# Edge scan of a graph recommender: bit values on ScalarE, 32-unit loop bodies, and a hop's sums in VectorE's unit

## The chip, the cores and the metric

One Trainium2 chip, all 8 cores, one launch. Each core computes 128 of the 1024 results and shares nothing with the others. The metric is the device time of the slowest core in microseconds (us). Times in texts and rows are us unless marked ns.

## What is computed

A graph of 37,500 nodes (12,500 users, 25,000 items) has 375,000 random weighted edges. Three rounds of propagation are averaged, and each (user, item) pair of the batch is scored by a dot product, to which a small low-rank term is added:

```python
all_emb = jnp.concatenate([user_emb, item_emb], axis=0)
acc = all_emb
e = all_emb
for _ in range(3):
    e = segment_sum(vals[:, None] * e[cols], rows, num_segments=37500)
    acc = acc + e
light = acc / 4
user_lm = 0.1 * ((phi3 @ phi4)[:, :1000] @ user_lm_T) + 0.9 * (phi2[:, :1000] @ user_lm_T)
y = 0.5 * sum(light[:12500][users] * light[12500:][items], axis=1) + sum(user_lm[users] * item_lm[items], axis=1)
```

The embeddings have 64 columns. `rows` and `cols` are the two ends of the edges.

## The kernel before

**Backwards from the batch.** A core never propagates all nodes. It starts at the batch nodes of its 128 pairs (called ends, at most 64 in a group; here all cores have one group) and asks three times which edges lead into the nodes wanted so far. Level 0 finds the edges whose row is an end. Level 1 finds the edges whose row is a source of level 0, level 2 those whose row is a source of level 1. The last level has the most edges and needs only their weighted sum.

**Layout.** The edges stand as 128 partitions x 2944 columns, as do all flat arrays (`word`, `keys`, `bit_mask`, `field(n)`).

**Start.** SP loads rows, columns and weights. VectorE and ScalarE split every row number into low digit, word number and bit, and write tables to HBM (L623 to L637). ScalarE then has nothing until the sets of level 0.

**Level 0.** VectorE compares all rows with one end at a time (L1344, 38 of them in a loop on each core), PE adds them up (L905). Then edges are picked: VectorE takes the eight largest keys of each partition (L1114), POOL fetches their records by indirect DMA (L525), and VectorE enters them in lists.

**Passes.** For levels 1 and 2, `pass_over` tests all edges against a bitmap of the wanted nodes. It runs over 46 chunks of 4 units, so 184 units of 2048 edges. For a unit SP broadcasts the low digits (L422) and word numbers (L426). ScalarE (`make_steps`, L700) or VectorE (`spread_low`, L1069 to L1072) makes step functions of the low digits; `VECTOR_UNITS` says which units are VectorE's (18 of 48). PE turns them into bitmap words (`words_of_low`, L822), three units ahead and in four banks; VectorE keeps those of the right word number (`mask_words`, L1083); PE transposes and sums them (`own_words`, L834); and once a chunk VectorE stores the result (`keep_words`, L1088). All engines run these units in bodies of `BODY_UNITS` = 48. The first body of pass 1 is written out, its other two are a loop, and 10 chunks stand behind as a tail. In pass 2 all three bodies are the loop. At the end of a pass `word` is combined with `bit_mask`, the bit value of each edge's row.

**Sets.** The edges picked at one level must be carried to their sources: sets of 4 x 128 edges go through a chain of four engines.

- ScalarE stages a set: copies of its rows, columns and weights (L642, L644), and four diagonals (L646).
- PE spreads the columns over the partitions (`spread_cols`, L789). VectorE (`carry`, L1153 to L1165) compares every column with every other (`sel`) and counts earlier duplicates (`earlier`), so that a duplicate goes to a trash row. It multiplies the gathered rows by the weights.
- PE sums duplicates and ends (`sum_cols`, L797 and L799), and ScalarE takes the sums (`take_sums`, L653 and L654).
- POOL (`add_sums`) adds them into HBM by four scatter-adds one after the other (L501), with the gathers of the other half of a turn between them (L483 and L485).

Two sets are a turn. Level 0's turns all run in pass 1 after chunk 3, where every engine stops its units until they are done (a point carry). Level 1's turns run in pass 2: the first three bodies carry two sets each, in the units `HOP_UNITS` = (11, 35) of the body; what is left is a point carry in the tail. There VectorE's `carry` stands in the hop unit, PE's sums three units later, and ScalarE's `take_sums` seven units later. A level's turns are at least `LEAST_ROUNDS`. At the end of a point carry PE waits until POOL is done with the level.

**Bits.** POOL makes the bit values in `bits_of_rows` (seven whole-array operations, L576 to L586) once level 0's sets are done, and then its iota for the next picks (L596). ScalarE converts them at the end of pass 1 (L757). The last level needs the raw rows again, which SP loads for it.

**Last level.** After pass 2 the found edges are closed up, and POOL gathers embeddings and weights for each (L535 and L537, 296 of each), with ScalarE scaling and PE summing behind it.

The order of work on each engine is the order of the program text; nothing schedules it. Each semaphore wait (L393) stands in `take`.

## Time and profile before

| | us |
|---|---|
| median of 3 runs (1911.18 to 1930.12) | 1920.35 |
| the profiled execution, its own time | 1910.83 |
| its span, core 0 | 1909.1 |
| the other cores' spans | 1729.7 to 1898.5 |
| PE / VectorE / ScalarE / POOL busy on core 0 | 537.1 / 899.9 / 612.5 / 907.3 |

On core 0 the stages are: start and level 0's comparisons to about 105, picks to 158.5, pass 1 from 158.5 to 492.2 (with level 0's sets to 234.5 and the bits to 292), picks of level 1 to 608.8, pass 2 to 951.4, last level to 1909.1. A mean over the span says little here, since each stage has another bound. The views to read are therefore the busy times of these stretches, and the timeline at the places where one engine keeps another waiting.

### The profile page before, as it was taken

To read this page: it belongs to the slowest core of one execution; us is meant where nothing else is said; L and a number is where in the kernel's file an instruction comes from. 1 tells how busy PE (TensorE), PEld (TensorE's weight loads), DVE (VectorE), ACT (ScalarE), POOL (GpSimd) and SP (SyncE) were. 2 spreads that over 40 slices of the span, in tenths; PEclk is the share of its full clock that TensorE was granted. 3 is DMA by queue.
4 is the path that set the end of the run, shared out by engine and by line. 5 is a ranking of instruction groups with operands and counts; after the bars stand their busy time and mean duration, and the time that the engine had idled before them with its cause. 6 is when DMAs were issued, how large, how long until landed. Compare 5 with 4: busy or idle time off the path is not lost. (4 is left out here: it accounts for less than half of the span.)

```text
span 1909.1 us, 17817 instructions; the slowest of 8 cores (1729.7 to 1909.1 us)
## 1 busy us (share of the span) xinstructions
PE 537.1 (28%) x4098; PEld 266.4 (14%) x4098; DVE 899.9 (47%) x1769; ACT 612.5 (32%) x794; POOL 907.3 (48%) x837
## 2 busy tenths in 40 slices
PE   1924205656212455664320010101101101111111
PEld 0301102222000222322120000001001000000001
DVE  5676299989895678685577079610000000000000
ACT  5005216989202687686300111111111111111111
POOL 0033591000362333344202688767667666767664
PEclk9965555555555555555555555555555555555555
DMA  7975206989301577675230100211111111111110
GB/s 251 348 203 115 35 28 203 279 247 270 111 1 29 156 226 215 203 221 125 64 86 8 23 18 17 71 23 24 22 22 26 23 22 23 25 21 26 21 23 16
DMA packets 110644, 184.71 MB, mean 97 GB/s; under 512 B 29357, under 2 KB 76717, under 8 KB 97645
## 3 DMA queue, kind: packets, MB, share of 16 engines
q1 hardware_dynamic: 79853, 157.05, 26.9%
q0 software_dynamic: 30288, 24.66, 8.6%
q10 hardware_dynamic: 432, 2.26, 0.3%
q14 instruction: 52, 0.43, 0.1%
q8 instruction: 19, 0.31, 0.1%
HBM read 155.70 MB, written 28.18 MB: 96 GB/s over the span
## 5 line engine op out<-in xcount | busy, mean ns | idle before, releaser
L700 ACT ACTIVATE work<-lists,step_bias 128x2048 f16<-128x2048 uint8 x230 | 439.0, 1989 | 133.7 <-ACTq L393 126.8
L535 POOL DMA_INDIRECT work<-emb,last_idx x296 | 297.5, 1005 | 246.4 <-POOLq L393 156.2
L537 POOL DMA_INDIRECT work<-weights,last_idx x296 | 299.5, 1012 | 90.2 <-issue 74.7
L1083 DVE SCALAR_TENSOR_TENSOR work<-work,digits,psum 128x512 f16<-128x512 uint8 x368 | 264.7, 739 | 135.4 <-DVEq L393 118.5
L842 PE MATMUL psum<-work 128*64 128x64 f32 x592 | 98.3, 321 | 812.9 <-issue 609.7
L684 ACT ACTIVATE work<-work,last_cvr 128x64 f32<-128x64 f32 x296 | 86.9, 340 | 715.7 <-ACTq L393 380.9
L822 PE MATMUL psum<-work,step_map 128*32 128x512 f16 x1472 | 226.4, 601 | 107.4 <-PEq L393 91.4
L1457 DVE TENSOR_TENSOR light<-light,psum 64x256 f32<-64x256 f32 x1 | 0.4, 414 | 536.8 <-DVEq L393 536.8
L525 POOL DMA_INDIRECT found<-edge_records,at_i x72 | 77.2, 1072 | 310.5 <-POOLq L393 291.3
L842 PEld LDWEIGHTS psum<-work 128*64 128x64 f32 x592 | 74.3, 216 | 837.1 <-issue 837.1
L501 POOL DMA_INDIRECT weights<-hop_work,dst x40 | 65.7, 1643 | 191.9 <-POOLq L393 144.2
L834 PE MATMUL psum<-select,work 128*128 128x4 f16 x1472 | 95.8, 170 | 210.5 <-PEq L393 203.2
L834 PEld LDWEIGHTS psum<-select,work 128*128 128x128 f16 x1472 | 69.0, 106 | 378.9 <-issue 378.9
L1070 DVE TENSOR_SCALAR work<-lists,lane_high 128x1024 f16<-128x1024 int16 x138 | 87.6, 635 | 0.9 <-issue 0.9
L1072 DVE TENSOR_SCALAR work<-work,lane 128x1024 f16<-128x1024 int16 x138 | 82.1, 595 | 0.0
L1069 DVE TENSOR_SCALAR work<-lists 128x1024 int16<-128x1024 int16 x138 | 76.3, 553 | 1.7 <-DVEq L393 1.4
L642 ACT ACTIVATE rcv<-lists 128x12 f32 (+1 forms) x14 | 2.8, 203 | 227.9 <-ACTq L393 227.9
L485 POOL DMA_INDIRECT hop_work<-emb,rc_i x56 | 57.4, 1024 | 19.5 <-issue 15.8
L822 PEld LDWEIGHTS psum<-work,step_map 128*32 128x32 f16 x1472 | 46.5, 101 | 125.5 <-issue 119.3
L1268 DVE TENSOR_REDUCE rounds_f<-psum 1x1 f32<-1x128 f32 x3 | 0.8, 279 | 130.1 <-DVEq L393 85.9
L483 POOL DMA_INDIRECT hop_work<-weights,rc_i x40 | 40.2, 1004 | 42.9 <-POOLq L393 31.0
L905 PE MATMUL psum<-hop_work,ident_h 128*128 128x512 f16 x228 | 53.6, 382 | 17.6 <-PEq L393 16.1
(265 smaller groups left out, 809.5 us busy)
## 6 DMA issues: line engine op xcount, KB each, us to landing
lists<-row_low_digits SPq DMA_DIRECT2D x92, 1024.0 KB
work<-row_words SPq DMA_DIRECT2D x368, 64.0 KB
weights<-zeros SPq DMA_DIRECT2D x72, 256.0 KB, 10.4
work<-emb,last_idx POOLq DMA_INDIRECT x296
work<-weights,last_idx POOLq DMA_INDIRECT x296
edge_records<-lists SPq DMA_DIRECT2D x1, 4416.0 KB, 16.1
lists<-rows SPq DMA_DIRECT2D x2, 1472.0 KB, 12.9
lists<-vals SPq DMA_DIRECT2D x2, 1472.0 KB, 20.3
```

The lines of the kernel that those rows point to most:

```text
L525: pool.indirect_dma_start(found[:, b, j, :], None, recs_dram, bass.IndirectOffsetOnAxis(at_i[:, b, j:j + 1], 0)).then_inc(s_found[b], 16)
L535: pool.indirect_dma_start(last_source[:, t, j, :], None, emb, bass.IndirectOffsetOnAxis(last_col(t, j), 0)).then_inc(s_last_got[t], 16)
L537: pool.indirect_dma_start(last_weight[:, t, j, :], None, weights[1], bass.IndirectOffsetOnAxis(last_row(t, j), 0)).then_inc(s_last_got[t], 16)
L684: last = act.activation(last_scaled[:, t, j, :], last_source[:, t, j, :], ACT.Copy, scale=last_v(t, j))
L700: act.activation(steps[:, b, :].rearrange("p (a s k) -> p a s k", s=2, k=64), low[:, h, u * UNIT:(u + 1) * UNIT].rearrange("p (a k s) -> p ...
L822: last = pe.matmul(map_bank[i % MAP_BANKS][r * WORD_LANES:(r + 1) * WORD_LANES, :], step_map[:, :], spread[:, b, r * RUN:(r + 1) * RUN], s ...
L834: last = pe.matmul(word_bank[h % 2][:, at:at + RUNS], masked[:, i % 2, c * P:(c + 1) * P], select[:, 0 if i in VECTOR_UNITS else 1, :], st ...
L842: last = pe.matmul(out_sums, last_weight[:, t, j, :], last_scaled[:, t, j, :], start=False, stop=False, skip_group_check=True)
L1069: dve.tensor_scalar(even_digits[:, b, :], pairs, P - 1, None, ALU.bitwise_and).then_inc(s_even_digits, 1)
L1070: dve.tensor_scalar(apart[:, :, 1, :], pairs.rearrange("p (a k) -> p a k", k=64), lane_high[:, 0:1], 0.5, ALU.is_ge, ALU.subtract)
L1072: dve.tensor_scalar(apart[:, :, 0, :], even_digits[:, b, :].rearrange("p (a k) -> p a k", k=64), lane[:, 0:1], 0.5, ALU.is_ge, ALU.subtrac ...
L1083: dve.scalar_tensor_tensor(masked[:, i % 2, :], word_of[:, h, u * RUN:(u + 1) * RUN], digits[:, 0:1], map_bank[i % MAP_BANKS][:, :], ALU.i ...
```

## The change

It has five parts.

1. **Bits.** `bits_of_rows` is gone from POOL. ScalarE computes the bit values at the start, behind its last DMA (L637), with one `tensor_tensor` by POOL among them. It stores them in HBM (`bits_dram`, 736 KB), and VectorE waits for that store ahead of its first picks. The last level loads the bits in place of the raw rows.
2. **Bodies.** `BODY_UNITS` is 32 in place of 48: five bodies in place of three, 6 tail chunks in place of 10. The first body is written out in both passes, the other four are the loop. Pass 2 carries sets in the four looped bodies (`HOP_UNITS` = (7, 23)), so eight sets in place of six, and level 1 has at least 5 turns in place of 4. Core 0 had 4 (40 scatter-adds at L501, 8 of them for level 0's one turn), core 7 had 5.
3. **Split.** VectorE makes the steps of 12 of 32 units in pass 1 (the same share as before) and of 10 of 32 in pass 2.
4. **Duplicate count.** In `carry` the product and the reduction over 128 x 512 become four instructions of 128 x 128 that compare, multiply and sum.
5. **Sums.** PE's `sum_cols` and `spread_cols` stand in the hop unit itself, in place of three units later.

```diff
-BODY_UNITS = 48
-VECTOR_UNITS = (0, 3, 6, 8, 11, 14, 16, 19, 22, 24, 27, 30, 32, 35, 38, 40, 43, 46)
+BODY_UNITS = 32
+VECTOR_UNITS = (None, (0, 3, 5, 8, 11, 13, 16, 19, 21, 24, 27, 29), (0, 3, 6, 9, 13, 16, 19, 22, 25, 29))
-HOP_UNITS = (11, 35)
+HOP_UNITS = (7, 23)
-    LEAST_ROUNDS = (1, BODIES + 1, MAIN + 1, 2)
+    LEAST_ROUNDS = (1, BODIES, MAIN + 1, 2)
...
                 take(sp, s_reload, 1)
+                sp.wait_ge(s_bits, 17)
...
-                sp.dma_start(raw_rows, rows).then_inc(s_reloaded, 16)
+                sp.dma_start(bit_mask[:, :], bits_dram).then_inc(s_reloaded, 16)
...
-            def bits_of_rows():
-                step(pool.tensor_scalar(bucket, raw_rows, P / 2 - 0.25, 1.0 / P, ALU.subtract, ALU.mult))
-                whole(bucket)
...
-            pool.wait_ge(s_rows_raw, 16)
+            pool.wait_ge(s_tens, 1)
+            pool.tensor_tensor(bucket, bucket, tens, ALU.add).then_inc(s_bucket, 1)
...
-                    if level == 0:
-                        bits_of_rows()
...
+            def whole(x):
+                step(act.activation(x, x, ACT.Copy, bias=float(3 << 22)))
+                step(act.activation(x, x, ACT.Copy, bias=-float(3 << 22)))
+
+            step(act.activation(bucket, raw_rows, ACT.Copy, scale=1.0 / P, bias=0.25 / P - 0.5))
+            whole(bucket)
+            step(act.activation(tens, bucket, ACT.Copy, scale=1.0 / BITS, bias=0.25 / BITS - 0.5))
+            whole(tens)
+            act.activation(tens, tens, ACT.Copy, scale=-float(BITS)).then_inc(s_tens, 1)
+            take(act, s_bucket, 1)
+            step(act.activation(bucket.bitcast(i32), bucket, ACT.Copy, scale=float(1 << 23), bias=float(127 << 23)))
+            act.activation(bit_mask[:, :], bucket, ACT.Copy).then_inc(s_bits, 1)
+            act.wait_ge(s_bits, 1)
+            act.dma_start(bits_dram, bit_mask[:, :]).then_inc(s_bits, 16)
...
-                        if level == LAST and i - 3 in HOP_UNITS:
-                            n = HOP_UNITS.index(i - 3)
+                        if hop and i in HOP_UNITS:
+                            n = HOP_UNITS.index(i)
                             sum_cols(n)
                             spread_cols(1 - n)
...
-                if level == 1:
-                    body(point=POINT_UNIT)
-                with pe.Fori(2 - level, BODIES) as k:
-                    body()
+                body(point=POINT_UNIT if level == 1 else None)
+                with pe.Fori(1, BODIES) as k:
+                    body(hop=(level == LAST))
...
-                settle(dve.tensor_tensor(compared[:, :, :], sel[:, h, :, :], before_e[:, :].unsqueeze(1).to_broadcast([P, SET, P]), ALU.mult))
-                settle(dve.tensor_reduce(earlier[:, h, :], compared[:, :, :], AX.X, ALU.add))
+                for j in range(SET):
+                    last = dve.scalar_tensor_tensor(compared[:, j, :], cols_bank[:, j * P:(j + 1) * P], c4[:, h, j:j + 1], before_e[:, :], ALU.is_equal, ALU.mult, accum_out=earlier[:, h, j:j + 1])
+                settle(last)
...
                             dve.wait_ge(s_packed, 18)
+                            dve.wait_ge(s_bits, 17)
```

ScalarE's and VectorE's bodies change in the same way as PE's. On ScalarE, behind the last DMA of the start, there stood before:

```order
L634 ACTIVATE lists<-lists 128x2944
L635 ACTIVATE lists<-lists 128x2944
L637 DMA rows_and_sources<-lists 128x2944
L735 TENSOR_LOAD groups_i
L735 ISA x2
```

and now, with the same arrays (`lists` holds `field(n)`):

```order
L618 ACTIVATE lists<-lists 128x2944
L620 DMA rows_and_sources<-lists 128x2944
L632 ACTIVATE lists<-lists 128x2944
L629 ACTIVATE lists<-lists 128x2944
L630 ACTIVATE lists<-lists 128x2944
L634 ACTIVATE lists<-lists 128x2944
L629 ACTIVATE lists<-lists 128x2944
L630 ACTIVATE lists<-lists 128x2944
L636 ACTIVATE lists<-lists 128x2944
L638 ACTIVATE lists<-lists 128x2944
L639 ACTIVATE bit_mask<-lists 128x2944
L641 DMA row_bits<-bit_mask 128x2944
```

Nine activations and a DMA have come in where ScalarE waited; POOL's one operation stands ahead of its iota. On PE, in the loop of pass 2, L834 is `own_words`, L822 `words_of_low`, and L797, L799 and L789 are a set's sums and the next spread. Before, the rows up to the sums of the first hop unit are, counted from unit 10:

```order
L834 MATMUL psum<-select,work 128x4 x4
L822 MATMUL psum<-work,step_map 32x512 x4
L834 MATMUL psum<-select,work 128x4 x4
L822 MATMUL psum<-work,step_map 32x512 x4
L834 MATMUL psum<-select,work 128x4 x4
L822 MATMUL psum<-work,step_map 32x512 x4
L834 MATMUL psum<-select,work 128x4 x4
L822 MATMUL psum<-work,step_map 32x512 x4
L834 MATMUL psum<-select,work 128x4 x4
L822 MATMUL psum<-work,step_map 32x512 x4
L797 MATMUL psum<-hop_work 128x64 x4
L799 MATMUL psum<-hop_work 64x64 x4
```

Now, counted from unit 6:

```order
L831 MATMUL psum<-select,work 128x4 x4
L819 MATMUL psum<-work,step_map 32x512 x4
L831 MATMUL psum<-select,work 128x4 x4
L819 MATMUL psum<-work,step_map 32x512 x4
L794 MATMUL psum<-hop_work 128x64 x4
L796 MATMUL psum<-hop_work 64x64 x4
L786 MATMUL psum<-hop_work,ones_f 128x512
```

The sums have moved from unit 14, three behind VectorE's 11, to VectorE's own unit 7.

## Rows read from the trace of the kernel before

**Rows 1.** Cores: span and mean granted clock of the second longest

```profile
core 7: 1898.5 us, clock 0.537
```

**Rows 2.** Core 0 by stretch: us, busy (xcount) of PE, PEld, DVE, ACT, POOL, clock, DMA

```profile
234.50:292.00 57.50, 4.89 (x56) 2.04 (x56) 57.02 (x13) 5.89 (x3) 56.36 (x7) 0.50 0.12 41
292.00:492.20 200.20, 126.50 (x1283) 49.86 (x1280) 183.61 (x379) 183.74 (x96) 3.46 (x2) 0.50 0.83 246
...
925.80:951.40 25.60, 17.20 (x180) 6.97 (x180) 23.57 (x50) 15.36 (x8) 0.00 (x0) 0.50 0.35 104
```

**Rows 3.** Timeline, core 0, behind level 0's sets: start, duration, instruction, [idle before]

```profile
234.97 0.75 DVE L1083 SCALAR_TENSOR_TENSOR work<-work,digits,psum 128x512 f16<-128x512 uint8 x1 [28.15 <-DVEq L393]
...
244.80 10.39 DVE L1070 TENSOR_SCALAR work<-lists,lane_high 128x1024 f16<-128x1024 int16 x1
...
283.54 6.38 POOL L585 TENSOR_TENSOR lists<-lists,keys 128x2944 f32<-128x2944 f32 x1 [0.18 <-POOLq L393]
...
292.83 2.70 POOL L596 IOTA keys<- 128x2944 int32 x1
...
297.44 0.21 DVE L1088 CAST word<-psum 128x64 int16<-128x64 f32 x1
```

**Rows 4.** Timeline, core 0, end of the last carry of pass 2

```profile
925.85 0.24 PE L834 MATMUL psum<-select,work 128*128 128x4 f16 x4 [32.99 <-PEq L393]
926.24 0.75 DVE L1083 SCALAR_TENSOR_TENSOR work<-work,digits,psum 128x512 f16<-128x512 uint8 x1 [29.95 <-DVEq L393]
...
935.03 0.22 DVE L1088 CAST word<-psum 128x64 int16<-128x64 f32 x1
```

**Rows 5.** Groups by line (count, busy, mean ns, idle), a DMA, VectorE behind the comparisons

```profile
L625 ACT ACTIVATE lists<-lists 128x2944 f32<-128x2944 f32 x1 | 4.1, 4131 | 4.2 <-DMA lists<-vals 4.2
L1344 DVE TENSOR_SCALAR hop_work<-word,ends 128x2944 f16<-128x2944 int16 x38 | 37.6, 991 | 18.9 <-DVEq L393 18.9
rows_and_sources<-lists ACTq DMA_DIRECT2D x1, 1472.0 KB, 11.2
...
104.49 0.26 DVE L1358 TENSOR_SCALAR lists<-zeros,lane 128x72 f32<-128x72 f32 x1 [1.80 <-DVEq L393]
```

**Rows 6.** Timeline, core 0, where loops jump back or begin

```profile
391.26 0.75 DVE L1083 SCALAR_TENSOR_TENSOR work<-work,digits,psum 128x512 f16<-128x512 uint8 x1 [5.69 <-DVEq L393]
...
405.02 2.00 ACT L700 ACTIVATE work<-lists,step_bias 128x2048 f16<-128x2048 uint8 x1 [3.66 <-ACTq L393]
...
631.69 0.75 DVE L1083 SCALAR_TENSOR_TENSOR work<-work,digits,psum 128x512 f16<-128x512 uint8 x1 [7.72 <-DVEq L393]
```

**Rows 7.** Timeline, core 0, sets of pass 2 on VectorE and ScalarE

```profile
640.60 0.23 DVE L1153 TENSOR_SCALAR to_trash<-rcv,lane 128x4 f32<-128x4 f32 x1
...
690.68 24.70 ACT L700 ACTIVATE work<-lists,step_bias 128x2048 f16<-128x2048 uint8 x13
...
845.76 0.38 ACT L653 ACTIVATE hop_work<-psum 128x256 f32<-128x256 f32 x1 [5.86 <-ACTq L393]
...
874.58 0.23 DVE L1153 TENSOR_SCALAR to_trash<-rcv,lane 128x4 f32<-128x4 f32 x1
```

**Rows 8.** Timeline, POOL's scatter-adds in pass 2, core 0, then (the last two) core 2

```profile
846.97 1.63 POOL L501 DMA_INDIRECT weights<-hop_work,dst  x1 [12.16 <-POOLq L393]
...
865.80 1.83 POOL L501 DMA_INDIRECT weights<-hop_work,dst  x1 [4.50 <-DMA weights<-hop_work,dst]
...
883.31 1.63 POOL L501 DMA_INDIRECT weights<-hop_work,dst  x1 [12.94 <-POOLq L393]
...
897.48 1.64 POOL L501 DMA_INDIRECT weights<-hop_work,dst  x1 [0.30 <-issue]
...
905.30 1.63 POOL L501 DMA_INDIRECT weights<-hop_work,dst  x1 [3.62 <-POOLq L393]
...
726.47 1.63 POOL L501 DMA_INDIRECT weights<-hop_work,dst  x1 [15.42 <-POOLq L393]
...
753.44 1.66 POOL L501 DMA_INDIRECT weights<-hop_work,dst  x1 [6.96 <-DMA weights<-hop_work,dst]
```

More of the change, by code:

```diff
@@ L382, in rec_kernel, with buffer_of @@
         s_fin, s_out = sem("s_fin"), sem("s_out")
-        def buffer_of(i):
-            if i in VECTOR_UNITS:
-                return VECTOR_UNITS.index(i) % 2
-            return sum(j not in VECTOR_UNITS for j in range(i)) % STEP_BUFFERS
+        def buffer_of(i, own):
+            if i in own:
+                return own.index(i) % 2
+            return sum(j not in own for j in range(i)) % STEP_BUFFERS
         def take(engine, semaphore, n):
@@ L687, in last_scale, with make_steps @@
                 act.sem_inc(s_last_scaled[t], 1)
-            def make_steps(chunk, more=True, hop=None, point=None):
+            def make_steps(chunk, level, more=True, hop=None, point=None):
+                own = VECTOR_UNITS[level]
                 h = chunk % BUFFERS
@@ L696, in make_steps @@
                     i = chunk * UNITS + u
-                    if i not in VECTOR_UNITS:
-                        b = buffer_of(i)
+                    if i not in own:
+                        b = buffer_of(i, own)
                         take(act, s_steps_used[b], 1)
@@ L742, in _ @@
                     act.sem_inc(s_low_here[0], 1)
-                    if hop == 0:
+                    for chunk in range(BODY):
+                        make_steps(chunk, level, point=None if hop else (POINT_UNIT + AHEAD, 0))
+                    with act.Fori(1, BODIES) as k:
                         for chunk in range(BODY):
-                            make_steps(chunk, point=(POINT_UNIT + AHEAD, 0))
-                        with act.Fori(1, BODIES) as k:
-                            for chunk in range(BODY):
-                                make_steps(chunk)
-                    else:
-                        with act.Fori(0, BODIES) as k:
-                            for chunk in range(BODY):
-                                make_steps(chunk, hop=(hop, k))
+                            make_steps(chunk, level, hop=(hop, k - 1) if hop else None)
                     for chunk in range(TAIL):
-                        make_steps(chunk, more=(chunk < TAIL - 1), point=(POINT_UNIT + AHEAD, BODIES) if hop else None)
-                    if hop == 0:
-                        take(act, s_bucket, 1)
-                        act.activation(bit_mask[:, :], bucket, ACT.Copy).then_inc(s_bits, 1)
+                        make_steps(chunk, level, more=(chunk < TAIL - 1), point=(POINT_UNIT + AHEAD, BODIES - 1) if hop else None)
                 take(act, s_ulm, 16)
@@ L811, in carry, with words_of_low @@
                     take(pe, s_source_here[h], 1)
-            def words_of_low(i):
-                h, u, b = i // UNITS % BUFFERS, i % UNITS, buffer_of(i)
-                spread, ready = (steps_dve, s_steps_dve) if i in VECTOR_UNITS else (steps, s_steps)
+            def words_of_low(i, own):
+                h, u, b = i // UNITS % BUFFERS, i % UNITS, buffer_of(i, own)
+                spread, ready = (steps_dve, s_steps_dve) if i in own else (steps, s_steps)
                 take(pe, ready[b], 1)
@@ L834, in own_words @@
                     last = pe.matmul(word_bank[h % 2][:, at:at + RUNS], masked[:, i % 2, c * P:(c + 1) * P],
-                                     select[:, 0 if i in VECTOR_UNITS else 1, :], start=True, stop=True)
+                                     select[:, 0 if i in own else 1, :], start=True, stop=True)
                 last.then_inc(s_masked_used[i % 2], 1)
@@ L1088, in keep_words, with read_chunk @@
                 return dve.tensor_copy(word[:, bass.ds(chunk * CHUNK_COLUMNS, CHUNK_COLUMNS)], word_bank[c % 2][:, 0:CHUNK_COLUMNS])
-            def read_chunk(chunk, c, first=False, last=False, hop=None):
+            def read_chunk(chunk, c, level, first=False, last=False, hop=None):
+                own = VECTOR_UNITS[level]
                 for u in range(UNITS):
@@ L1094, in read_chunk @@
                     coming = (i + AHEAD) % BODY_UNITS
-                    if coming in VECTOR_UNITS and not (last and u + AHEAD >= UNITS):
-                        spread_low(coming)
-                    mask_words(i)
+                    if coming in own and not (last and u + AHEAD >= UNITS):
+                        spread_low(coming, own)
+                    mask_words(i, own)
                     if u == 1 and not first:
@@ L1329, in pass_over @@
                 settle(keep_words(CHUNKS - 1, CHUNKS - 1))
-                if level == 1:
-                    take(dve, s_bits, 1)
                 settle(dve.tensor_tensor(word[:, :], word[:, :], bit_mask[:, :], ALU.bitwise_and))
```

71 lines of the change are left out of this document (33 added, 38 removed).

## The prediction

> **What bounds the kernel now.** The cores come first: the slowest sets the time, and it is core 0 with 1909.1; the next, core 7, has 1898.5 [rows 1]. The profiled execution took 1910.83, so 1.7 lie around the span, and the median of the runs shown is 9.5 above it. I reckon in differences against core 0's trace and put them on the median, 1920.35.
>
> Next the busy time by stretch. From 234.5 to 292 VectorE is busy for 57.02 with 13 instructions and POOL for 56.36 with 7 [rows 2]. Thirteen instructions of VectorE don't cost that by themselves: in the next stretch 379 take 183.61, 0.48 each [rows 2]. The timeline shows what happens. A step instruction of VectorE (L1070) takes 10.39 while POOL works on a whole array [rows 3]. Each of POOL's bit operations holds one of VectorE's, and the units of pass 1 stand. In the stretch behind it ScalarE (183.74) and VectorE (183.61) are both full for 200.20 [rows 2]: pass 1 then runs at 200.20 / 168 units = 1.19 a unit, and neither has room. Pass 2 is bound by the sets: at its last point carry PE waits 32.99 and VectorE 29.95 until POOL has finished the level [rows 4]. The last level, from 951.4 on, is POOL's gathers and is not touched.
>
> **The bits in pass 1.** Without `bits_of_rows` VectorE goes on as it does after any carry. From the first mask behind the carry to the second store of words took 297.44 - 234.97 = 62.47 [rows 3]; in the same place of pass 2, where POOL has nothing, it took 935.03 - 926.24 = 8.79 [rows 4]. So 53.7 are lost to POOL. POOL's iota (2.70 [rows 3]) stays and moves right behind the sets, where it still holds an instruction of VectorE. I take **-51**. A floor for the gain is the time of the six waits alone, some 45; it can't be over 54. ScalarE's conversion (L757) goes from the end of pass 1 as well, where VectorE was the later one; I count nothing.
>
> **The bits at the start.** ScalarE is free from its last DMA at 45.6 to the first sets. Seven activations on the whole array at the 4.13 of L625 [rows 5] end at 45.6 + 7 x 4.15 = 75; POOL's operation (6.38 [rows 3]) ends at 81; the two last activations at 90; and the store, 736 KB, takes less than the 11.2 of 1472 KB [rows 5], so it lands at 98 to 101. VectorE's wait for it stands where L1358 stands now, 104.49 [rows 5]. The wait is covered by 3 to 6, and more if the comparisons get later. They do: POOL's 6.38 falls among the 38 comparisons (0.99 each, 18.9 idle between them [rows 5]) and holds one. Their loop has half a microsecond of slack a round, which takes back little of that, since PE is behind it. +5 for this and +1 for the iota that now follows it: **+6**, between 0 (all taken up) and +14 (the store late by 8 as well).
>
> **The bodies, pass 1.** Where VectorE's loop jumps back, its next mask comes late, by 5.69, and ScalarE then stands for 3.66 [rows 6]; the four banks hide the difference. Pass 1 jumped back once and now does so three times, as five bodies stand in place of three. Two more at 3.66 are **+7**. Above, at 5.69 each with nothing hidden, +12; below, if the shorter bodies make the jumps free, -4, the old one saved.
>
> **Pass 2.** Here four edits meet. The first carry stood in unit 11 and now stands in unit 39 (7 of the second body). ScalarE does 22 of 32 units, at 24.70 / 13 = 1.90 each [rows 7], so a unit is 1.31, and 28 units are +36.6: the first carry moves from 640.60 [rows 7] to 677.2. From a carry on VectorE to the first scatter-add it took 883.31 - 874.58 = 8.7 [rows 7, 8] where nothing stood between, and now with PE in the same unit and the shorter count it takes 8.2 in every body. (Before, PE came three units later and ScalarE waited 5.86 for it [rows 7]; that wait shrinks by about 4 a set.) The first set of POOL starts at 685.4.
>
> Then eight sets follow in the loop, and two in the tail: core 0 had 4 turns and must now do 5, the second body's sets being the first. What is the time from set to set? POOL's own chain: three steps from first to fourth scatter-add took 865.80 - 846.97 = 18.8 beside units [rows 8]. The fourth step, up to the next set where that was ready, took 905.30 - 897.48 = 7.8 [rows 8]. That is 26.8 with no load on the fourth and, as I take it, **28** with some. VectorE's and PE's pace: a set came every 883.31 - 846.97 = 36.3 over 24 units [rows 8]. Eight units fewer at 1.19 [rows 2] and some 2 of ScalarE's wait give 24.7, and 5.69 more at every second one for the jump back [rows 6]: 27.5. The two agree. The ninth set starts at 685.4 + 8 x 28 = 909.4. Then 22.0 for it (883.31 to 905.30 [rows 8]) and 20.55 for the tenth and the end of the wait (905.30 to 925.85 [rows 8, 4]): PE goes on at 952, where it went on at 925.85, **+26**. Behind it 8 units are left (6 tail chunks less the first four) in place of 24; at 25.6 / 24 = 1.07 each [rows 2], this gives back **-17**. Net **+9**. With 26.8 a set it is 0; the slowest set seen, on core 2, took 753.44 - 726.47 = 27.0 for three steps [rows 8], so 34.8 in all, which gives +63.
>
> **The rest.** The duplicate count replaces two instructions by four smaller ones and saves about 0.5 a carry. It is in the 8.2 above, and elsewhere POOL hides it: nothing. Level 0's turns end as before. The reload of the bits is half the bytes of the raw rows in a place where VectorE has other work: nothing. The last level: nothing.
>
> **The sum.** -51 + 6 + 7 + 9 = -29. On the profiled execution that is 1910.8 - 29 = 1882, on the median 1920.35 - 29 = **1891**. Core 7, 10.6 shorter, already had 5 turns, so its fifth costs it nothing and it stays below core 0.
>
> **Rivals.** *Jumps cost nothing (A).* What delays VectorE at 391.26 and at the entry of pass 2 (7.72 at 631.69 [rows 6]) may be the bringing in of instructions, and VectorE's loop bodies shrink by a third (297 to 199 instructions with their waits in pass 1, 331 to 227 in pass 2). If they now stay in reach, the term of pass 1 goes from +7 to -4 and the entry saves up to 7.7: 1891 - 11 - 8 = **1872**. For it: the late mask stands exactly at the jump. Against it: in pass 2 the jumps then save nothing while POOL's chain is the longer. The Trainium skill, "Runtime: NRT & Kernel Launch", section "Instruction fetch mechanics", says that an engine other than TensorE holds two pages of 256 instructions and that a taken branch outside them waits for a fetch. By this rule a body of 199 or 227 would mostly lie in the two pages and one of 297 or 331 would often not, which is this rival.
>
> *The sets of pass 2 take the gain (B), the slower side.* POOL's chain bounds the loop, five turns are run where core 0 had four, and there are fewer units beside each set, so that broadcasts and gathers meet more often. The price is eight times the set. The whole gain is gone at 28 + 29 / 8 = 31.6 a set; at 34.8 the end is 54 later than forecast: 1891 + 54 = 1945, and at 34, **1939**. For it: core 2's set of 27.0 for three steps, and 34.8 with the fourth. Against it: core 0's own three steps above took 18.8.
>
> *The bits' cost only moves (C).* If the store lands late, or POOL's operation and the iota hold the comparisons longer than they take themselves, as each holds whatever VectorE has next, +6 becomes up to +14; and if VectorE is held by something else behind the carry, the gain is 30 instead of 51. Together 1891 + 8 + 21 = **1920**. Against it: the same place in pass 2 ran free in 8.79.
>
> *The change doesn't do what it says:* since POOL's array operations are read directly off the diff as gone, I give that no chance of its own.
>
> **How the numbers follow.** The forecast, 1891, has .60; A .25; B .08; C .07. A measurement of this kernel tells about 1% from no change: that is 1901 and 1940. The forecast's own range is 1878 to 1906 (sets of 26.8 to 30, the start 0 to +8, and a median of runs that lie 19 apart), and some .25 of its weight lies above 1901. A is faster altogether. So faster is .60 x .75 + .25 x .95 = .68, less a little for what I have not seen: **.66**. B and C share themselves between the same and slower: slower **.06**, same **.28**. The range goes from A's lower side, 1862, to the forecast's upper side and the beginning of B and C, **1918**.
>
> **What would show it.** Right: no whole-array operation of POOL between level 0's sets and its iota, and VectorE's L1070 below 1 there but for one; ScalarE's bit activations over by 90 and VectorE's wait for the store not the last ahead of its first picks; pass 1 about 44 shorter; masks late by 5 to 6 at four-body jumps; POOL's sets 27 to 29 apart in the loop of pass 2; PE going on after the last point carry 25 later against the start of the pass, with 8 units behind. Wrong: sets of over 31 apart (B); a pass 1 that is shorter by under 35 (C) or by over 52 (A); or another core than 0 as the slowest, with a sum of its own.

## The result, and the profile after

The changed kernel took 1858.32 us (median of 4, 1850.55 to 1868.77) beside 1925.23 for the kernel before: ratio 0.966, interval 0.957 to 0.975. That is faster, as forecast, and by more: 1891 with a lower end of 1862 was on record. Three more measurements of the same kernel, with its parts beside it, gave 0.980 (0.971 to 0.989), 0.976 (0.969 to 0.984) and 0.978 (0.973 to 0.982). The first was the lowest of four; the last paragraph of this section says why.

The spans of the changed kernel, for core 0 and core 7 [rows 1]:

```profile
core 0: 1848.8 us, clock 0.540
core 7: 1819.6 us, clock 0.540
```

Core 0 stays the slowest. Its 1909.1 - 1848.8 = 60.3 are found by cutting both traces at the same instructions of VectorE: the first keys (L1362, now L1358), the step map of a pass, the first carry of a set, the first mask behind a point carry, the second store of words behind it, the last mask.

| stretch of core 0 | before | after | difference | forecast |
|---|---|---|---|---|
| start, to the first keys | 104.8 | 113.5 | +8.7 | +6 |
| picks of level 0, to the step map | 54.0 | 49.5 | -4.5 | 0 |
| pass 1, to the first carry | 25.4 | 24.5 | -0.9 | 0 |
| level 0's sets | 50.7 | 46.2 | -4.5 | 0 |
| to the second store behind them (POOL's bits) | 62.5 | 8.0 | -54.5 | -51 |
| rest of pass 1, to the next keys | 197.1 | 190.8 | -6.3 | +7 |
| picks of level 1 | 114.7 | 115.5 | +0.8 | 0 |
| pass 2, to its first carry | 31.4 | 65.3 | +33.9 | +36.6 |
| sets of pass 2, to the mask behind them | 285.6 | 269.4 | -16.2 | -10.5 |
| units behind, to the last mask | 23.3 | 5.0 | -18.3 | -17 |
| last level | 959.6 | 961.1 | +1.5 | 0 |

The timeline of the changed kernel's core 0 behind level 0's sets, to be held against [rows 3]:

```profile
233.20 2.58 POOL L581 IOTA keys<- 128x2944 int32 x1 [2.80 <-DMA hop_work<-emb,rc_i]
233.77 2.38 DVE L1080 SCALAR_TENSOR_TENSOR work<-work,digits,psum 128x512 f16<-128x512 uint8 x3 [24.08 <-DVEq L395]
237.86 0.22 DVE L1085 CAST word<-psum 128x64 int16<-128x64 f32 x1
241.75 0.21 DVE L1085 CAST word<-psum 128x64 int16<-128x64 f32 x1
```

POOL's iota stands right beside the masks and holds none of them: three masks take 2.38 and the second store comes 7.98 after the first mask. Masks were not held by POOL's array operations either: in the trace of the kernel before, in the midst of the bits (234.5 to 292 [rows 2]), two took their usual 1.39, while the step instructions around them took 6.6 to 10.4.

```profile
265.42 1.39 DVE L1083 SCALAR_TENSOR_TENSOR work<-work,digits,psum 128x512 f16<-128x512 uint8 x2
```

The iota is over before VectorE's next step instruction begins, at 236.07. The stretch of 7.98 was 8.79 where POOL had nothing [rows 4]. The 2.7 that the forecast left for the iota were not lost; the whole 54.5 of the bits are gone.

The start, on ScalarE, POOL and VectorE of the same core:

```profile
46.91 2.66 ACT L632 ACTIVATE lists<-lists 128x2944 f32<-128x2944 int32 x1 [0.40 <-ACT lists L618]
...
73.24 2.66 ACT L638 ACTIVATE lists<-lists 128x2944 int32<-128x2944 f32 x1 [6.99 <-ACTq L395]
78.70 0.35 ACTq L641 DMA_DIRECT2D row_bits<-bit_mask  x1
```

```profile
66.33 6.79 POOL L574 TENSOR_TENSOR lists<-lists 128x2944 f32<-128x2944 f32 x1 [42.90 <-ACT lists L636]
73.08 3.31 POOL L581 IOTA keys<- 128x2944 int32 x1
```

```profile
67.42 10.64 DVE L1339 TENSOR_SCALAR hop_work<-word,ends 128x2944 f16<-128x2944 int16 x3 [0.54 <-DVEq L395]
```

A whole-array activation takes 2.66 here, where the one of [rows 5] took 4.13, so ScalarE is done at 78.7 in place of 90 and the store is far from the path. The two are not alike: L625 writes `records[:, :, 1]`, every third element. An activation of the same size that writes one element after the other, L630, took 2.66 in the trace of the kernel before too:

```profile
33.97 2.66 ACT L630 ACTIVATE work<-lists 128x2944 uint8<-128x2944 int32 x1
```

VectorE's three comparisons, of 0.99 each elsewhere, take 10.64 beside POOL's addition and iota, and the loop has too little slack to take it back: +8.7. Half of that returns behind it on core 0: in the picks VectorE waited 1.10 and 3.89 for fetched records and now waits 0.26 twice. (On the other cores the picks are between 0.1 longer and 2.9 shorter.)

Pass 2, from the first set to the end of the point carry, on POOL, then PE:

```profile
621.42 1.63 POOL L504 DMA_INDIRECT weights<-hop_work,dst  x1 [53.60 <-POOLq L395]
650.27 1.63 POOL L504 DMA_INDIRECT weights<-hop_work,dst  x1 [4.86 <-POOLq L395]
...
840.17 1.62 POOL L504 DMA_INDIRECT weights<-hop_work,dst  x1 [3.75 <-POOLq L395]
```

```profile
882.29 0.24 PE L831 MATMUL psum<-select,work 128*128 128x4 f16 x4 [37.27 <-PEq L395]
```

Eight sets take 840.17 - 621.42 = 218.8, 27.3 each where 28 was forecast; two more and the wait end at 882.3, 42.1 later (42.5 forecast). POOL bounds them: it never waits longer than 7 ahead of a set's first scatter-add, VectorE's carry stands 13 ahead of it for the second set and 32 for the eighth, and PE waits 37.27 for POOL at the end.

The last level is the same code in both, and it is where runs of one kernel differ. On core 0 it took 959.6 in the profile before, 961.1 here, and 982.8, 987.5 and 967.4 in the three later profiles of the changed kernel. POOL's waits for semaphores there were 157 and 158 in the first two, and 179, 189 and 170 in the later ones; what makes them longer was not found. The time ahead of the last level varies too, by less: the last mask of core 0 starts at 887.6 here and at 890.0, 898.0 and 903.6 in the later ones, most of it in pass 2 (339.6, 344.0, 347.6 and 351.7). A comparison of single runs carries some 25 us from the one and up to 16 from the other; the first measurement had the low end of both.

### The profile page after: what moved, and what is told of

Same layout as the page of the kernel before. It is cut to its first block and busy times, and to the rows that moved or that the text cites. A ratio compares the mean times of both kernels' runs of the same rounds, so it can differ in the third digit from the quotient of the medians.

```text
span 1848.8 us, 18067 instructions; the slowest of 8 cores (1696.7 to 1848.8 us)
## 1 busy us (share of the span) xinstructions
PE 539.0 (29%) x4134; PEld 270.9 (15%) x4134; DVE 843.1 (46%) x1824; ACT 656.8 (36%) x829; POOL 883.4 (48%) x855
## 5 line engine op out<-in xcount | busy, mean ns | idle before, releaser
L705 ACT ACTIVATE work<-lists,step_bias 128x2048 f16<-128x2048 uint8 x241 | 458.9, 1988 | 42.9 <-ACTq L395 41.0
L540 POOL DMA_INDIRECT work<-weights,last_idx x296 | 297.0, 1003 | 90.2 <-issue 74.7
L819 PE MATMUL psum<-work,step_map 128*32 128x512 f16 x1472 | 219.3, 583 | 105.1 <-PEq L395 96.4
L504 POOL DMA_INDIRECT weights<-hop_work,dst x48 | 78.5, 1635 | 170.8 <-POOLq L395 123.5
L488 POOL DMA_INDIRECT hop_work<-emb,rc_i x64 | 63.9, 998 | 23.0 <-issue 16.5
L486 POOL DMA_INDIRECT hop_work<-weights,rc_i x48 | 50.3, 1048 | 45.5 <-POOLq L395 31.2
L902 PE MATMUL psum<-hop_work,ident_h 128*128 128x512 f16 x228 | 55.0, 394 | 24.5 <-PEq L395 22.3
L1067 DVE TENSOR_SCALAR work<-lists,lane_high 128x1024 f16<-128x1024 int16 x127 | 61.9, 487 | 0.0
L1069 DVE TENSOR_SCALAR work<-work,lane 128x1024 f16<-128x1024 int16 x127 | 60.8, 479 | 0.1
L1066 DVE TENSOR_SCALAR work<-lists 128x1024 int16<-128x1024 int16 x127 | 54.2, 427 | 1.7 <-DVEq L395 0.7
```

The lines of the kernel that those rows point to most:

```text
L488: pool.indirect_dma_start(source[:, h, j, :], None, emb, bass.IndirectOffsetOnAxis(col_i[:, h, j:j + 1], 0)).then_inc(s_got[h], 16)
L504: pool.indirect_dma_start(weights[level], bass.IndirectOffsetOnAxis(dst[:, h, j:j + 1], 0), sums[:, h, j, :], None, compute_op=ALU.add).th ...
L540: pool.indirect_dma_start(last_weight[:, t, j, :], None, weights[1], bass.IndirectOffsetOnAxis(last_row(t, j), 0)).then_inc(s_last_got[t], 16)
L705: act.activation(steps[:, b, :].rearrange("p (a s k) -> p a s k", s=2, k=64), low[:, h, u * UNIT:(u + 1) * UNIT].rearrange("p (a k s) -> p ...
L819: last = pe.matmul(map_bank[i % MAP_BANKS][r * WORD_LANES:(r + 1) * WORD_LANES, :], step_map[:, :], spread[:, b, r * RUN:(r + 1) * RUN], s ...
L1067: dve.tensor_scalar(apart[:, :, 1, :], pairs.rearrange("p (a k) -> p a k", k=64), lane_high[:, 0:1], 0.5, ALU.is_ge, ALU.subtract)
```

## The experiments

**The parts, on one chip.** Bits alone (part 1) is the kernel before with these edits:

```diff
-                    if level == 0:
-                        bits_of_rows()
...
+            step(act.activation(bucket, raw_rows, ACT.Copy, scale=1.0 / P, bias=0.25 / P - 0.5))
...
+            act.dma_start(bits_dram, bit_mask[:, :]).then_inc(s_bits, 16)
```

> The kernel before with part 1 alone (bit values on ScalarE at the start, bits reloaded). Theory R (of the 66 us that pass 1 lost, the bits are about 55 and the free jumps of the shorter bodies about 11): pass 1 on core 0 gets 54 to 60 shorter, VectorE still comes 5 to 6 late at the jump back of pass 1 and of pass 2, the start is 8 to 9 longer, and the kernel is 42 to 50 us faster, ratio about 0.976. Theory K (all 66 hang on the bits, for the jump's lateness is only knock-on of POOL's operations): pass 1 66 shorter and no late mask at its jump; ratio about 0.967.

Bits, bodies and split (parts 1 to 3) is the changed kernel with the old count and the old place of the sums:

```diff
-                        if hop and i in HOP_UNITS:
+                        if hop and i - 3 in HOP_UNITS:
...
+                settle(dve.tensor_reduce(earlier[:, h, :], compared[:, :, :], AX.X, ALU.add))
```

> Parts 1, 2 and 3 (bits, 32-unit bodies, split), with the old duplicate count and PE's sums three units after VectorE's. Theory R: against part 1 alone pass 1 gets another 8 to 12 shorter, with no late mask at any jump back; pass 2 stays within 6 of before's 340, POOL's sets in the loop 27 to 29 apart; ratio about 0.968. Theory K: nothing beyond part 1 alone, jumps as late as before.

The first of these two edits alone:

> The changed kernel with PE's sums three units after VectorE's, as before (all but part 5). If POOL's chain of scatter-adds bounds the sets (theory P), the sums' place only moves POOL's first start by 4 us, and pass 2 is 0 to 5 longer than the changed kernel's 340. If PE's wait bounds them (theory Q), each of eight sets costs 3 to 4 more and pass 2 is 25 to 30 longer.

And the changed kernel beside them:

> The changed kernel itself on the same chip as its parts: ratio 0.966 as measured, pass 1 on core 0 66 shorter than before, jumps back without a late mask, sets of pass 2 27 apart.

Later, on a chip of the same speed, all but the bodies (48 units and the old split with parts 1, 4 and 5), and the changed kernel again:

> The kernel before with bits at the start, the new duplicate count and PE's sums in VectorE's unit, but 48-unit bodies and the old split (all but parts 2 and 3). Pass 1 as with the bits alone (194 to 199 from the second store to its end in place of 190), late masks at the jumps. Pass 2: a set no longer makes ScalarE wait 5.86, the 3.69 of VectorE behind a set shrink, and six sets save 2 to 4 each: 12 to 24 shorter than with the bits alone. If POOL's chain hid that: under 5.

> The changed kernel again, on the chip of these runs: pass 2 on a core that had 4 turns 0 to 5 longer or shorter than with all but the bodies if the 32-unit bodies bring nothing there (two more sets against an earlier end of the units), 190 in the rest of pass 1 in place of 194 to 199, no late mask at a jump.

Ratios to before: 0.978, 0.979, 0.973 and 0.980 on the first chip, all within one another's intervals, 0.976 and 0.976 on the second. The time of core 0 up to the last mask, free of the last level's noise, says more:

| core 0 | bits' place | rest of pass 1 | pass 2 | last mask at |
|---|---|---|---|---|
| before | 62.5 | 197.1 | 340.3 | 949.5 |
| bits alone | 10.0 | 195.4 | 345.8 | 904.2 |
| + bodies and split | 8.0 | 189.8 | 354.8 | 904.7 |
| + count | 8.0 | 190.2 | 356.3 | 905.7 |
| + sums (changed), same chip | 8.0 | 189.3 | 344.0 | 890.0 |
| changed, first profile | 8.0 | 190.8 | 339.6 | 887.6 |
| changed, second chip, 2 profiles | 8.0 | 192.4, 192.7 | 347.6, 351.7 | 898.0, 903.6 |
| all but bodies and split, second chip | 10.0 | 190.5 | 327.2 | 879.1 |

The changed kernel's last mask comes 46 to 62 earlier than before; the bits are 45 of it. The bodies with their split give 6 in pass 1 and take 9 in pass 2 on core 0 (354.8, where within 6 of 340 was expected), and 12 to 24 on the six other cores that had 4 turns. On the second chip the changed kernel's pass 2 is 20 to 30 longer on all seven than with all but the bodies. So they lose there; on core 7, which had 5 turns anyway, pass 2 fell from 369.3 to 338.2, and with all but the bodies it is 357.4.

The count and the sums can't be told apart. On core 0 the count changes nothing and the sums in the unit take 12.3 off pass 2; but four profiles of the changed kernel differ by 12 there, and on the other seven cores the count takes 2.5 to 14.6 off, the sums between -4.5 and +7.3. Together they shorten pass 2 on all eight cores, by 0.4 to 16 (with 48 units by 8 to 19, but between two chips).

What the sums do is seen on VectorE behind a set with the sums three units later:

```profile
630.20 0.75 DVE L1080 SCALAR_TENSOR_TENSOR work<-work,digits,psum 128x512 f16<-128x512 uint8 x1 [3.69 <-DVEq L395]
```

Such a wait stands behind each of the eight sets there; in the changed kernel it is 2.0 to 2.1. Its units then pass faster: its eighth carry comes 171.5 after the first in place of 193.4. POOL stays nearly as slow beside units (27.3 against 28.6 a set) but gets its last sets alone, at 21 to 23. So on core 0 neither theory held as put: POOL's chain bounds, and yet something was to be had, since a set beside units costs POOL 5 or 6 more than one without. What the sums alone are worth stays open.

**Split and iota.** On another chip (before: 2063 us, and core 7 the slowest, with 4-turn cores far below it):

```diff
-..., (0, 3, 6, 9, 13, 16, 19, 22, 25, 29))
+..., (0, 3, 5, 8, 11, 13, 16, 19, 21, 24, 27, 29))
```

> The changed kernel with the split of pass 1 in pass 2 too (12 of 32 units on VectorE in place of 10). Theory P (POOL's chain bounds pass 2 of the changed kernel): the first carry comes 3 to 4 earlier (from 65 to 61 after the pass begins) and the rest stays at 269 to 274 on core 0. Theory V (VectorE's pace bounds it): each of 16 units between sets costs VectorE about 0.17 more, sets 2 to 3 further apart, pass 2 15 to 25 longer.

> The changed kernel with POOL's first iota ahead of its array addition (the next group's iota behind a group), so that it is done before VectorE's comparisons as in the kernel before. If POOL's array work holds VectorE for its full length (theory H), the comparison loop loses about 3.3 of its 8.7 extra us: VectorE's first keys come at 109 to 110 on core 0 in place of 113. If only part of it counts because of slack in the loop: under 1. The whole kernel: no difference that can be measured (0 to -4).

Ratios 0.963 and 0.963. With the split of 12 the first carry of core 7 came 65.0 after the pass began, against 67.4 in the other run, and the rest took 278.4 against 273.8: the split is worth 2 to 3 ahead of the sets. Behind the first carry it takes 4.6 on core 7 and gives 3.7 on core 0, which is within what runs differ by, so the 15 to 25 of theory V fell. The iota's place made no difference on cores 0 and 7 (first keys at 113.2 and 119.8, 112.7 and 119.5 in the other run); on cores 1 to 3 they came 1.3 to 3.5 earlier. On core 7 two comparisons took 7.77 beside the addition alone, where three took 10.93 beside both, but VectorE then waited 2.11 and 0.80 for PE, which it had not; so the loop lost the same. Theory H failed for the loop's time; the iota does hold comparisons, but the loop loses as much by waits without it.

**Bits back on POOL**, all else as changed:

> The changed kernel with the bit values back on POOL behind level 0's sets (part 1 undone, all else kept). From the first mask behind the carry of pass 1 to the second store of words: 60 to 63 in place of 8.0; VectorE's 16-bit step instruction there lasts about 10; the start is 8 to 9 shorter and the picks behind it 4 longer. Sum about 49 slower than the changed kernel, ratio to the kernel before about 0.995.

Ratio 0.981 against 0.963 (0.995 was expected), core 7 2019.8 against 1965.6. The place took 56.5 in place of 8.0 (60 to 63 expected), and VectorE's instructions there, of some 0.45 each elsewhere, show whose time it is:

```profile
238.38 7.61 DVE L1065 TENSOR_SCALAR work<-lists 128x1024 int16<-128x1024 int16 x1
245.91 10.39 DVE L1066 TENSOR_SCALAR work<-lists,lane_high 128x1024 f16<-128x1024 int16 x1
256.22 10.38 DVE L1068 TENSOR_SCALAR work<-work,lane 128x1024 f16<-128x1024 int16 x1
```

**The jumps back.** With 48 units VectorE's mask was late at every jump back, 4.5 to 6.7 on all eight cores before; with 32 units at none. Bits alone kept it:

```profile
341.30 0.75 DVE L1083 SCALAR_TENSOR_TENSOR work<-work,digits,psum 128x512 f16<-128x512 uint8 x1 [5.64 <-DVEq L395]
```

First the length of VectorE's bodies, with nothing else changed:

```diff
                     mask_words(i, own)
+                    for n in range(pad):
+                        dve.sem_inc(s_bits, -1 if (i * pad + n) % 2 else 1)
```

> The changed kernel with semaphore increments (+1, -1 in turn, nobody waits for them) added to VectorE's looped bodies alone: four a unit in pass 1 (199 to 327 instructions), two a unit in pass 2 (227 to 291). The work is the same, the bodies are as long as before or longer. Theory R (a jump back is free only while the body is short): masks at the jumps back, 32 units apart, come 5 to 6 late again in pass 1 and in pass 2, and ScalarE waits about 3 to 4 there. Rival U (the lateness came with 48 units or with the old split): no late mask at a jump; pass 1 longer only by the increments themselves, some 128 of 0.03 to 0.06 us a body.

No mask was late at a jump, and the rest of pass 1 took 189.5 to 192.0. Theory R fell. Then PE's, alone and with VectorE's:

> The changed kernel with semaphore increments added to PE's looped bodies alone: twelve a unit in pass 1 (595 to 979 instructions as PE counts them, two a matmul; before it was 891), ten a unit in pass 2 (673 to 993; before 969). VectorE's bodies are those of the changed kernel. Padding VectorE's bodies alone made no mask late. Theory T (the late mask at a jump comes with the length of PE's body): masks 5 to 6 late again at the jumps back, 32 units apart, in both passes. Theory W (it needs VectorE's body as well, or hangs on the 48 units): none.

> The changed kernel with both paddings, VectorE's (199 to 327 and 227 to 291) and PE's (595 to 979 and 673 to 993): both bodies at least as long as before, at 32 units. Theory T: late masks as with PE's padding alone. If only the two together bring them: late here, and not with either alone. If neither run has them, the number of instructions in the bodies is not the cause, and the 48 units are (chunks and buffers per body, or where the code lies).

PE now set the pace (rest of pass 1: 321), and the longest wait at a jump was 2.6. These two say less than the first, since VectorE waits for PE in most units there and a fetch could hide in it. With the first run, the length of VectorE's body is not enough of a cause: 326 instructions in pass 1 were in time, 296 had been late. "All but the bodies" gave the hint: its pass 1 had no late mask, its pass 2 two, and against bits alone VectorE's code ahead of pass 1 is 8 instructions longer. The loops' places in VectorE's code, counted in the built program's file:

| kernel | pass 1's loop | late | pass 2's loop | late |
|---|---|---|---|---|
| before | 763 to 1058 | yes | 1649 to 1978 | yes |
| bits alone | 764 to 1059 | yes | 1649 to 1978 | yes |
| all but bodies | 772 to 1067 | no | 1657 to 1994 | yes |
| changed | 678 to 875 | no | 1553 to 1786 | no |
| VectorE padded | 678 to 1003 | no | 1681 to 1978 | no |

Late are those that touch four blocks of 128 (pass 1's 763: blocks 5 to 8), in time those that touch up to three. Blocks of 256 don't sort them: 1649 to 1978 lies within two and was late. So the loops were only shifted, by increments ahead of pass 1:

```diff
             def pass_over(level):
+                if level == 1:
+                    for n in range(16):
+                        dve.sem_inc(s_bits, -1 if n % 2 else 1)
```

> The kernel before with 16 semaphore increments that nobody waits for on VectorE, once, ahead of pass 1. Nothing in the loops changes; they only stand 16 instructions later in VectorE's code: pass 1's loop at 779 to 1074 in place of 763 to 1058, pass 2's at 1665 to 1994 in place of 1649 to 1978, so each now touches three blocks of 128 instructions in place of four. In all runs so far the masks at a jump were late where a loop touched four such blocks (the kernel before, bits alone, all but bodies in pass 2) and never where it touched up to three (32 units, VectorE padded, all but bodies in pass 1). Theory B (blocks): no late mask at any of the three jumps; pass 1 4 to 7 shorter, pass 2 5 to 11 shorter; ratio 0.991 to 0.995. Rival (lateness hangs on the 48 units or the work in them): all three late by 5 to 6 as before, ratio 1.

> The changed kernel with VectorE's padding, which had no late mask, and 86 increments once ahead of pass 1, so that the same loops stand at 764 to 1089 and 1767 to 2064 and touch four blocks of 128. Theory B: masks at the jumps, 32 units apart, late by 4 to 7 in both passes. Rival: none, as without the shift.

The shift of 16 cleared pass 1's jump (779 to 1074) on all eight cores; pass 2's two (1665 to 1994, three blocks by the count) stayed late by 4.4 to 6.2, which theory B had not forecast. The rest of pass 1 took 190.0 in place of 197.1. The whole kernel: 1.0005 (0.996 to 1.005). The increments cost time themselves: the picks of level 0 on core 7, up to the step map, took 51.1 with 16 of them, 53.6 with 40 and 57.5 with 86, against 49.6 or 49.7 with none, so 0.09 to 0.10 each (0.03 to 0.06 was expected of those in the padded loops). And the shift of 86 brought the lateness back into the padded kernel at every jump, three in each pass. The first of pass 1 and the first of pass 2:

```profile
305.26 0.75 DVE L1080 SCALAR_TENSOR_TENSOR work<-work,digits,psum 128x512 f16<-128x512 uint8 x1 [6.61 <-DVEq L395]
...
688.61 0.75 DVE L1080 SCALAR_TENSOR_TENSOR work<-work,digits,psum 128x512 f16<-128x512 uint8 x1 [5.06 <-DVEq L395]
```

Its rest of pass 1 took 208.8, so 17 for three jumps, 5.7 each. That a DMA brings the code is on the page, in its queues (packets, MB, share). Before, with the shift of 16, padded, and padded with the shift of 86:

```profile
q14 instruction: 52, 0.43, 0.1%
```

```profile
q14 instruction: 47, 0.39, 0.1%
```

```profile
q14 instruction: 35, 0.29, 0.1%
```

```profile
q14 instruction: 66, 0.54, 0.1%
```

One jump cleared is 5 packets less, six jumps made late 31 more, the same on all eight cores. They stand at the jump: in the trace of the kernel before, core 0, packets of this queue start at 388.5, 391.3 and 396.6, around the late mask at 391.26 [rows 6]; with the shift of 16 none starts between 380.9 and 420.4. Each has 8192 bytes, and VectorE's part of the program file has 64 bytes an instruction, so a packet is 128 instructions. For pass 2 the border had to lie between a start at 1667 (late) and 1681 (in time), so a larger shift was tried:

> The kernel before with 40 increments ahead of pass 1 in place of 16. With 16, pass 1's mask at the jump was in time and pass 2's two still late; read from all runs, the border that counts in pass 2 lies where a loop starts between 1667 and 1681, and this loop now starts at 1689. Theory B: no late mask at any jump, also in pass 2; the 3.69 behind each set stays. Pass 2 5 to 11 shorter on a core, ratio 0.992 to 0.998. Rival: pass 2's two stay late by 4 to 6, since there the 48 units with their sets are the cause.

The kernel before, shifted by 40 (loops at 803 to 1098 and 1689 to 2018), has no late mask at any jump on any core, and 37 packets, 52 less three times 5:

```profile
q14 instruction: 37, 0.30, 0.1%
```

So the place of the loop decides, and nothing in its work. The ratio is 0.994 (0.989 to 0.999): three jumps of some 5.5, less 4 for the increments, are worth about half a per cent. Theory B itself, the count of blocks, holds only with a border that was found and not forecast: in pass 2 the file's count puts one at 1664, and it acts between 1667 and 1681. The start of the loop sorts the runs as well. Late loops begin 4 to 25 instructions ahead of a multiple of 128, or 1 or 3 behind it, and those in time 4 to 38 behind it. No run set a loop of 198 or 234 instructions, which can't touch four blocks, to begin at the end of one, so the two readings were not told apart.

**48 units, shifted.** All but the bodies has 48 units, few jumps and as many turns as are needed; only its jumps were late. Shifted by 10 and by 34:

> All but the bodies (bits, count, sums in the unit; 48 units, old split), with 10 increments ahead of pass 1, so that both loops touch three blocks. Theory B: no late mask at a jump; on a core of 4 turns pass 2 takes 315 to 322 in place of 327, against 335 to 347 of the changed kernel, and core 0 ends 15 to 25 earlier than in the changed kernel; ratio 0.965 to 0.972 where core 0 is the slowest. On a core of 5 turns pass 2 is some 10 to 20 longer than the changed kernel's, so where such a core is the slowest the changed kernel is the better one.

> All but the bodies, shifted by 34, so that pass 2's loop starts at 1691. Theory B: no late mask at a jump; pass 2 on core 0 8 to 16 shorter than the 328 of the shift by 10, so 312 to 320; the kernel 0 to 15 faster than with the shift by 10 (ratio 0.9735 there). Rival: late masks and pass 2 as there.

> The changed kernel on the same chip: ratio 0.966 to 0.98, as in three calls before; pass 2 334 to 347 on core 0.

By 10, pass 2's masks (1667 to 2004, three blocks by the count) were still late, by 7 to 10, and the ratio was 0.9735 (0.967 to 0.980) beside 0.9777 (0.973 to 0.982) for the changed kernel: no difference that can be told. By 34, on a chip where the kernel before takes 2055, no jump was late. Core 0's pass 2 took 18.5 + 254.7 + 22.6 = 295.8 (312 to 320 was expected, but on this half of the chip the entry of the pass is in time), where the changed kernel with its iota ahead took 340.2 on that core of the chip of 2063. The kernel was at 0.962 (0.956 to 0.967), the changed kernel's two variants, on the chip of 2063, at 0.963: no difference that can be told, for core 7 with its 5 turns ends last there (1983.1), and its pass 2 gains nothing by 48 units (357.3 against 346.1). Where core 0 is the slowest, this version should gain up to 44 over the changed kernel, by the 340.2 and 295.8; on such a chip it was not run, so a gain over the changed kernel as a whole is not shown.

## Why the prediction was right and wrong

- **What bounds the kernel; bits in pass 1:** right, in place and in kind. POOL's array operations held VectorE's. -54.5 measured, -51 forecast, half a us more than the 54 that it was said could not be exceeded: the iota held nothing, as it met only masks.
- **Start:** +8.7 against +6, inside its bounds. The store is hidden, by more than was worked out: the row that the activations were priced by (4.13) writes every third element, and they take 2.66, as L630 did. That the later start would give back 4.5 in the picks was not seen.
- **Level 0's sets:** "end as before" was short by 4.5 on core 0. The other cores, but for core 5 with its two turns, show 45 to 57 there with and without the change, and on core 0 it is 46.2 to 46.6 in all four profiles of the changed kernel; why is open.
- **The bodies, pass 1: this step failed.** The forecast took each jump back as late and priced two more at +7. The jumps became free, and pass 1 lost 6.3 in place of gaining 7. Pass 1 in all was 66 shorter, where over 52 stood as a sign of A. Rival A had the size (-4 for the term, 1872 in all) and the kind of cause: VectorE's code is brought in at the jump, as the packets show. Its reason, that shorter bodies stay in reach, is not the whole: longer bodies in pass 1 (326 for 296) stayed free, and the old bodies shifted by 40 instructions became free. What counts is where the loop lies in blocks of 128. By the count of blocks a body of 198 or 234 can't touch four and would be free anywhere; by the start of the loop the changed kernel was lucky in its places. The Trainium skill, "Runtime: NRT & Kernel Launch", section "Instruction fetch mechanics", speaks of two pages of 256 instructions, outside which a taken branch waits for a fetch. The wait is what the packets show; the size is not: here packets have 128 instructions, and pass 2's loop from 1649 to 1978 was late though it lies within two pages of 256. What holds the instructions, and how it is filled, is not shown.
- **Jumps, pass 2:** the same error. The extra 5.69 at every second set did not exist; by these runs it did not matter, since POOL's chain was the longer, as forecast.
- **Pass 2:** first carry +33.9 for +36.6, sets 27.3 for 28, end of the sets and the units behind as worked out; net -0.7 for +9. The three terms were each a little high. That the 32-unit bodies cost there was right: +9 with the old count and sums, and -11 for the new ones on the same chip, which the forecast had put into its 8.2 and not as a term of their own.
- **The size of the whole:** -60 on the profiled cores for -29. The jumps of pass 1 are 13 of the missing 31, pass 2 is 10, level 0's picks and sets 10, the bits 3.5, less 3 of the start and 2 of the picks of level 1 and the last level. That the first measurement, 1858, came below the 1862 is in part luck of the draw: pass 2 and the last level were at the low end of what they vary by. The three later ratios give some 1920.35 x 0.978 = 1878.
- **Rivals B and C:** did not come. POOL's sets bound pass 2 but never at 31.6 a set on average.

## What to carry to other kernels

Work that holds another engine's instructions belongs where that engine has room, not only where its own is idle: the seven operations on POOL cost 54 beside VectorE's units; on ScalarE, with one left for POOL, they cost 9 at the start. A loop's jump back is priced by where its code lies as well as by its length, so measure it at the jump, and try a shift before changing the loop. Price an instruction by a row that writes in the same order, not only by one of the same size. And where a long tail varies from run to run, compare the stretches ahead of it, on all cores and with more than one profile: ratios could not tell these kernels apart, the last mask showed the 45 of the bits, but on core 0 it moves by 16 between profiles of one kernel, and a part worth less than that needs all eight cores.

## What the runs showed of the hardware

- Loops on VectorE of 296 to 338 instructions came 4.2 to 9.6 late at the jump back where they touched four blocks of 128, with 5 more instruction packets a jump (of 8192 bytes, 128 instructions). With three blocks they came in time, but for two loops whose start, at 1665 and 1667, lies just behind a border. Sixteen idle instructions far ahead of the loop can decide.
- POOL's array operations hold VectorE's 16-bit `tensor_scalar` for 6.6 to 10.4 at a time, and its iota holds the comparisons (three took 10.93 beside addition and iota, two 7.77 beside the addition alone). VectorE's masks, which read PSUM, were held by neither: two took 1.39 amid the array operations, three 2.38 beside the iota.
- A whole-array activation of 128x2944 took 2.66 where it writes one element after the other, 3.6 where it writes every second 16-bit element (`packed_out`), and 4.1 where it writes every third of 32 bits (`records`). The order was not varied by itself.
- The entry of pass 2 is late by 12 to 16 (two or three masks) on one half of the chip only, cores 0 to 3 where the kernel before takes some 1920, 4 to 7 where it takes 2055 to 2063, and the last level on core 0 differs by up to 26 between runs of one program. Neither was explained.
